# The seam between two stages of a two-layer block: tail of the gated stage and head of the next attention in one written order

## The chip, the cores and the metric

One core of one Trainium2 chip runs the whole kernel. The metric is the device time of one execution in microseconds. The profile is one execution recorded by the hardware profiler; its times are given from the start of the span.

## What is computed

The input is x of shape 8 x 256 x 128 in float32: 2048 rows, which the kernel holds as 16 tiles of 128 rows, two tiles for each of the 8 sequences. First comes a linear attention with exponential features and a layer norm, added to x. Then comes a two-layer block, whose layers are the part of interest:

```python
h = shift_token(x)                      # the upper 64 channels come from the row before
q, k, v = jnp.split(h @ wqkv, 3, axis=-1)          # 8 heads of 64
q = l2norm(q) * qs;  k = l2norm(k) * ksc
q, k = rotary_xpos(q, k)
o = local_attention(q, k, v)            # windows of 64, each sees the one before
x = x + o @ wo
h = layernorm(shift_token(x)) * lg + lb
a, g = jnp.split(h @ w1 + b1, 2, axis=-1)
x = x + (a * gelu(g)) @ w2 + b2
```

Both layers do this (`DEPTH = 2`), and a last layer norm and addition end the kernel.

## The kernel before

Each engine has a program of its own, written out in Python; semaphores order them. The stages follow each other: linear attention of all sequences, then for each layer l the local attention of 16 tiles (stage B) and the gated feed-forward of 8 sequences (stage C).

PSUM is split by hand into three buffers of two banks, `wide[0]` to `wide[2]` (128 x 1024), and two single banks, `bank[0]` and `bank[1]` (128 x 512).

**Stage B** is a software pipeline, `b_step(k)` for k from 0 to TILES + 3 on each engine. For tile i, TensorE transposes the input (`b_input_turned`, line 1432) into `wide[0]`; ScalarE copies it into `hT` with the upper half shifted by a column (`b_shifted`, 695 and 696); TensorE projects queries and keys into the halves of `wide[1]` and values into `bank[0]` (`b_project`, 1436). ScalarE squares queries and keys (703, 707), VectorE sums the squares per head (`b_squared_norms`, 1079) and multiplies by the sine table (`b_sine`); GpSimd raises the sums to the power -0.5 (460) and limits them (462). One step later VectorE multiplies by the cosine table (`b_cosine`), adds (1086) and scales by the norms (`b_normalised`, in line 830 as all products are); TensorE turns the result (`b_turned`, 1462) and makes values. Scores, softmax, weighted values and the output projection follow in steps k - 2 to k - 4. Before the change `b_queries` and `b_keys` of tile i > 0 wait until VectorE has read the tile before out of `wide[1]` (`q_rot`, `k_rot`).

**Stage C** has `c_step(m, ahead)` for sequence m, which on TensorE makes the gate half of the hidden layer of m + 1 in `wide[1]` (`c_hidden(m + 1, 1)`, 1595), the value half in `wide[0]` (`c_hidden(m + 1, 0)`), normalised input of m + 2 (`c_normed`, 1590), and the out-projection of m in `wide[2]` (1624). `ahead` says how many sequences are left to fetch. ScalarE does Gelu (777) and the affine step (783); VectorE multiplies gate and value (`c_gated`, 1164), waiting for the out-projection of m, and adds it to the stream (`c_added`, 1170). The first five steps run in a hardware loop, the last three (`BATCH - 3` on: ahead 2, 1, 0) are written out.

So at the seam between stage C of layer 0 and stage B of layer 1 each engine ended its three written steps, then ran `b_step(0)` and `b_step(1)`. After `b_step(0)` ScalarE runs a dummy Exp (line 814), which brings the table load. GpSimd has nothing at the seam but `head_norms(0)`. SyncE loaded the attention weights of layer 1 long before (line 388, issued at 318.8 us) and issues, for each tile, two copies of the values to other partitions (`values_beside`, 422).

At the seam from the first attention to layer 0 a joint order was already written out by hand (the branch `if l == 0`).

Of the kernel before, what the change touches and what calls it, by code (L numbers as in the profile page):

```python
# [17 lines left out]
P = 128  # L18
# [8 lines left out]
UPS = SEQ // P  # L27
# [61 lines left out]
def build(nc, x, Wqkv, bqkv, Wout, bout, omega, nodes, weights, wqkv, q_scale, k_scale, wo, ln_g, ln_b,  # L89
          w1, b1, w2, b2, c_rot_cos, c_rot_sin, c_masks, c_ident, c_causal, c_owner, c_node, out):  # L90
    with ExitStack() as ctx:
# [254 lines left out]
        def turn_at(g):  # L346

            return 1 if g else 2

        def flat(t):  # L350
            return t.rearrange("p a c -> p (a c)")

# [248 lines left out]
        def _(act):  # L601
            def copy(dst, src):
                return nc.scalar.activation(dst, src, ACT.Copy)  # L603
# [85 lines left out]
            for l in range(DEPTH):  # L689

                def b_shifted(i):
                    b, u = i // UPS % 2, i % UPS
                    act.wait_ge(hT_ps, l * STEPS_B + i + 1)
                    at = u * P
                    copy(hT[0:64, b, at:at + P], wide[0][0:64, 0:P]).then_inc(hT_sb, 1)
                    copy(hT[64:P, b, at + 1:at + 1 + P], wide[0][64:P, 0:P]).then_inc(hT_sb, 1)

                def b_squares_q(i):
                    m = l * STEPS_B + i
                    act.wait_ge(q_ps, m + 1)  # L700
                    if m:
                        act.wait_ge(b_ss_ready, m)
                    nc.scalar.activation(b_sq[:, 0:INNER], wide[1][:, 0:INNER], ACT.Square).then_inc(sqq_sb, 1)  # L703

                def b_squares_k(i):
                    act.wait_ge(k_ps, l * STEPS_B + i + 1)
                    nc.scalar.activation(b_sq[:, INNER:2 * INNER], wide[1][:, INNER:2 * INNER],  # L707
                                         ACT.Square).then_inc(sqk_sb, 1)

                def b_values(i):  # L710
                    m = l * STEPS_B + i
# [83 lines left out]
                if l == 0:  # L795
# [6 lines left out]
                    b_squares_k(0)  # L802
                    a_turned_out(last)
                    b_step(1)
                for k in range(0 if l else 2, TILES + 4):
                    if k == TILES + 1:
                        c_shifted(m1)
                    b_step(k)
                    if k == TILES + 2:
                        c_shifted(m1 + 1)  # L810

                        nc.scalar.activation(act_none[:], ident[:, 0:1], ACT.Gelu)
                    if l and k == 0:
                        nc.scalar.activation(act_none[:], ident[:, 0:1], ACT.Exp)

                act.wait_ge(ffn_w_loaded, (l + 1) * (FFN_LOADS * 16))
                c_affine(m1)
                c_step(m1 - 1, 3, first=True)
                with act.Fori(0, BATCH - 3) as b:
                    c_step(m1 + b, 3)  # L820
                for b in range(BATCH - 3, BATCH):
                    c_step(m1 + b, BATCH - 1 - b)


        @block.vector
        def _(dve):
# [225 lines left out]
            for l in range(DEPTH):  # L1052
# [4 lines left out]
                def b_cosine(i, a):  # L1057
                    m, at = l * STEPS_B + i, l * UPS + i % UPS
                    if a == 0 and m:
                        dve.wait_ge(rot_ready, m)  # L1060
                    here = slice(a * INNER, (a + 1) * INNER)
                    mult(b_ra[:, here].rearrange(heads, d=DIM), wide[1][:, here].rearrange(heads, d=DIM),
                         t_cos[:, at, a].unsqueeze(1).broadcast_to([P, HEADS, DIM])).then_inc(k_rot if a else q_rot, 1)

                def b_sine(i, a):
                    m, at = l * STEPS_B + i, l * UPS + i % UPS
                    if a and m:
                        dve.wait_ge(rot_sum, m)
                    here = slice(a * INNER, (a + 1) * INNER)
                    swapped = wide[1][:, here].rearrange(halves, h=HEADS, b=2)[:, :, ::-1, :]  # L1070
# [130 lines left out]
                if l == 0:  # L1201
# [16 lines left out]
                    b_sine(1, 1)  # L1218
                    b_sine(1, 0)
                    a_input2(last)  # L1220
                for k in range(0 if l else 2, TILES + 4):
                    b_step(k)
                    if k == TILES + 1:
                        c_stats(m1)
                    if k == TILES + 2:
                        c_normalised(m1)
# [3 lines left out]
                if l < DEPTH - 1:  # L1230
                    with dve.Fori(0, BATCH - 3) as b:
                        c_step(m1 + b, b, 3)
                    for b in range(BATCH - 3, BATCH):
                        c_step(m1 + b, b, BATCH - 1 - b)
# [16 lines left out]
        def _(pe):  # L1251
# [172 lines left out]
            for l in range(DEPTH):  # L1424

                def b_input_turned(i):
                    m = l * STEPS_B + i
                    pe.wait_ge(xc_ready, l * STEPS_C + i // UPS + 1)
                    if i >= 4:

                        pe.wait_ge(o_ready, m - 3)
                    T.transpose(wide[0][:, 0:P], xc[:, i], ident[:]).then_inc(hT_ps, 1)

                def b_project(i, a, out):
                    at = i % UPS * P
# [3 lines left out]
                def b_queries(i):  # L1439
                    m = l * STEPS_B + i  # L1440
                    pe.wait_ge(hT_sb, 2 * m + 2)
                    if i:

                        pe.wait_ge(q_rot, 2 * m)
                    b_project(i, 0, wide[1][:, 0:INNER]).then_inc(q_ps, 1)

                def b_keys(i):
                    if i:

                        pe.wait_ge(k_rot, 2 * (l * STEPS_B + i))  # L1450
                    b_project(i, 1, wide[1][:, INNER:2 * INNER]).then_inc(k_ps, 1)

                def b_values(i):
                    if 0 < i < 3:

                        pe.wait_ge(v_sb, l * STEPS_B + i)
                    b_project(i, 2, bank[0][:]).then_inc(v_ps, 1)

                def b_turn(i, a, out):
# [133 lines left out]
                def c_hidden(m, g):  # L1593
# [2 lines left out]
                                        c_hT[:], start=True, stop=True)  # L1596
                    last.then_inc(w1_gate_ps if g else w1_ps, 1)

                def c_step(m, ahead, first=False):
# [12 lines left out]
                    if ahead >= 2:  # L1612
                        c_normed(m + 2)
                    if ahead >= 3:
                        c_back(m + 3)
                    if not first:
                        if ahead < 1:
                            pe.wait_ge(act_ready, (m + 1) * HCH)
                        if ahead < 2:

                            pe.wait_ge(xc_ready, STEPS_C + m)
                        for u in range(UPS):
                            for c in range(HCH):
                                last = T.matmul(wide[2][:, u * CH:(u + 1) * CH], c_act[:, c, u * P:(u + 1) * P],
                                                c_w2[:, c], start=c == 0, stop=c == HCH - 1)
                        last.then_inc(w2_ps, 1)

                m1 = l * STEPS_C

                if l == 0:  # L1630

                    last = BATCH - 1
                    a_values(4 * BATCH - 1)
                    a_out(last - 1)
                    b_input_turned(0)
                    pe.wait_ge(ay_sb, last)
                    a_turned_back(last)
                    pe.wait_ge(attn_w_loaded, ATTN_LOADS * 16)
# [34 lines left out]
                for b in range(BATCH - 3, BATCH):  # L1673
                    c_step(m1 + b, BATCH - 1 - b)


# [21 lines left out]
```

## Time and profile before

| | us |
|---|---|
| median of 3 runs | 561.96 |
| lowest and highest | 561.70, 562.52 |
| profiled execution | 561.93 |
| its span, first to last instruction | 560.1 |
| matmuls busy | 511.0 (91%) |
| VectorE busy | 449.8 (80%) |
| ScalarE busy | 346.1 (62%) |
| GpSimd busy | 263.2 (47%) |

The mean granted clock of TensorE is 0.978 of full speed. Busy shares are averages over the stages; the seam of interest lies at about 350 to 371 us. A matmul in float32 is recorded as two instructions. "Idle" in a row is the time just before the group in which its engine did nothing, with the instruction whose end released it. Times of two starts on an engine can be subtracted: that is what a step cost the queue.

### The profile page before, as it was taken

What the parts mean: (1) busy time and instruction counts of PE and PEld (TensorE: products, weight loads), DVE (VectorE), ACT (ScalarE), POOL (GpSimd) and SP (SyncE); (2) the same over time, 40 slices, a digit from 0 to 9 for tenths busy, and PEclk for the clock granted to TensorE, in tenths of its full rate; (3) what the DMA queues carried; (4) which work ended last, traced back from release to release, by engine and by line L of the source; (5) the groups of instructions that cost most, each with busy time, mean ns of one, the idle gap of its engine ahead of it and who ended that gap; (6) DMA issues with size and microseconds to landing.
All of it is one profiled execution on the core that took longest, in us unless ns stands there. A gap on an engine that the chain in (4) does not pass through costs nothing.

```text
span 560.1 us, 14038 instructions
## 1 busy us (share of the span) xinstructions
PE 511.0 (91%) x5388; PEld 362.7 (65%) x5388; DVE 449.8 (80%) x913; ACT 346.1 (62%) x797; POOL 263.2 (47%) x237
## 2 busy tenths in 40 slices
PE   8799999999985799999999999769999999998982
PEld 3456666665653477777777778536777777777762
DVE  6667878977679999999998466399999999955676
ACT  4355545555442688888887754368888888875530
POOL 4587688766334442442444343044424424444455
PEclk9699999999996999999999999999999999999998
DMA  6400000000000111110111100001103201100001
GB/s 166 124 1 2 2 2 2 2 1 3 1 1 0 40 39 23 38 41 21 39 42 40 54 24 0 0 20 40 39 22 64 58 20 40 39 22 1 0 19 56
DMA packets 17226, 16.10 MB, mean 29 GB/s; under 512 B 5091, under 2 KB 12685, under 8 KB 17165
## 3 DMA queue, kind: packets, MB, share of 16 engines
q1 hardware_dynamic: 17164, 15.26, 11.4%
q8 instruction: 41, 0.67, 0.5%
q14 instruction: 21, 0.16, 0.1%
HBM read 5.69 MB, written 1.05 MB: 12 GB/s over the span
## 4 chain that ended last, share of the span: by engine, by line
PE 37%; issue 27%; POOLq 19%; POOL 10%; DVE 5%; ACT 1%; DMA 0%; SPq 0%; DVEq 0%
POOLq L461 15%; PE wide L1436 9%; PE wide L1525 5%; PE bank L1546 4%; PE wide L1462 4%; PE wide L1495 4%; PE bank L1436 4%; POOL xc L541 2%; POOLq L540 2%; POOLq L449 2%; POOL rstd L450 2%; PE bank L1513 2%; PE wide L1513 2%; PE bank L1536 2%; PE wide L1481 2%
## 5 line engine op out<-in xcount | busy, mean ns | idle before, releaser
L460 POOL TENSOR_TENSOR b_rn<-b_ss,power 128x16 f32<-128x16 f32 x32 | 94.2, 2942 | 159.8 <-DVE b_ss L1079 159.8
L460 POOL TENSOR_TENSOR a_rn<-a_ss,power 128x64 f32<-128x64 f32 x7 | 74.3, 10612 | 20.8 <-DVE a_ss L898 20.8
L1436 PE MATMUL wide<-b_wqkv,hT 128*128 128x512 f32 x128 | 69.5, 634 | 9.7 <-DVE b_ra L830 9.1
L732 ACT ACTIVATE b_p<-wide,b_mx 128x128 f32<-128x128 f32 x256 | 69.5, 390 | 4.1 <-DVE b_mx L1102 4.1
L628 ACT ACTIVATE a_exp<-wide,feat_bias 128x1024 f32<-128x1024 f32 x32 | 35.7, 1114 | 29.8 <-PE wide L1285 29.6
L1308 PE MATMUL wide<-a_f 64*128 64x128 f32 x768 | 52.6, 285 | 0.0
L1308 PEld LDWEIGHTS wide<-a_f 64*128 64x128 f32 x768 | 46.7, 192 | 6.7 <-issue 5.5
L1595 PE MATMUL wide<-c_hT,c_w 128*128 128x256 f32 x192 | 47.9, 385 | 2.6 <-ACT c_hT L783 1.8
L1079 DVE TENSOR_REDUCE b_ss<-b_sq 128x16 f32<-128x1024 f32 x32 | 39.0, 1218 | 11.7 <-ACT b_sq L707 11.7
L1102 DVE TENSOR_REDUCE b_mx<-wide 128x8 f32<-128x1024 f32 x32 | 39.1, 1223 | 8.5 <-PE wide L1495 6.3
L830 DVE TENSOR_TENSOR a_S<-wide,causal 128x1024 f32<-128x1024 f32 x32 | 39.1, 1222 | 8.3 <-PE wide L1308 7.9
L1525 PEld LDWEIGHTS wide<-b_vb,b_pT 128*64 128x64 f32 x512 | 32.2, 137 | 20.7 <-issue 18.9
L1462 PEld LDWEIGHTS wide<-ident,b_qk_rot 128*128 128x128 f32 x256 | 29.5, 141 | 24.0 <-issue 13.5
L603 ACT ACTIVATE a_S<-wide 128x512 f32<-128x512 f32 x32 | 19.2, 599 | 40.2 <-PE wide L1308 40.2
L830 DVE TENSOR_TENSOR b_rb<-wide,t_sin 128x512 f32<-128x512 f32 x64 | 40.9, 681 | 0.0
L830 DVE TENSOR_TENSOR b_ra<-wide,t_cos 128x512 f32<-128x512 f32 x64 | 40.9, 680 | 0.0
L1285 PE MATMUL wide<-a_qkT,omega_pad 64*128 64x512 f32 x128 | 37.6, 666 | 2.9 <-ACT a_exp L628 1.5
L703 ACT ACTIVATE b_sq<-wide 128x512 f32<-128x512 f32 x32 | 19.1, 598 | 33.9 <-PE wide L1436 33.9
L1595 PEld LDWEIGHTS wide<-c_hT,c_w 128*128 128x128 f32 x192 | 34.0, 190 | 9.4 <-DVE c_act L1164 3.0
L830 DVE TENSOR_TENSOR b_qk_rot<-b_ra,b_rn 128x1024 f32<-128x1024 f32 x32 | 39.8, 1242 | 0.3 <-POOL b_rn L462 0.2
L1086 DVE TENSOR_TENSOR b_ra<-b_ra,b_rb 128x1024 f32<-128x1024 f32 x32 | 38.9, 1215 | 0.2
L1462 PE MATMUL wide<-ident,b_qk_rot 128*128 128x128 f32 x256 | 33.6, 274 | 4.8 <-DVE b_qk_rot L830 4.8
(168 smaller groups left out, 1167.2 us busy)
## 6 DMA issues: line engine op xcount, KB each, us to landing
b_vb<-b_v SPq DMA_DIRECT2D x64, 130.0 KB, 2.4
b_wqkv<-L_ffn_wqkv SPq DMA_DIRECT2D x2, 768.0 KB, 5.1
result<-f_y SPq DMA_DIRECT2D x8, 128.0 KB, 1.8
c_w<-L_ffn_w SPq DMA_DIRECT2D x4, 170.5 KB
x<-L_attn_x SPq DMA_DIRECT2D x1, 512.0 KB, 5.4
b_wo<-L_ffn_wo SPq DMA_DIRECT2D x2, 256.0 KB, 5.5
x<-L_attn_x SPq DMA_DIRECT2D x2, 128.0 KB, 2.3
x<-L_attn_x SPq DMA_DIRECT2D x1, 256.0 KB, 3.1
```

Of the source, the lines that this page charges most:

```text
L460: G.tensor_tensor(out, x, power[:, 0:1].broadcast_to(list(out.shape)), ALU.pow)
L461: pool.drain()
L732: last = nc.scalar.activation(b_p[:, h], wide[2][:, h * KEYS:(h + 1) * KEYS], ACT.Exp, bias=b_mx[:, h:h + 1], scale=-1.0)
L830: return V.tensor_tensor(out, a, b, ALU.mult)
L1079: V.tensor_reduce(out=b_ss[:], in_=b_sq[:].rearrange(heads, d=DIM), axis=AXX, op=ALU.add).then_inc(b_ss_ready, 1)
L1086: V.tensor_tensor(b_ra[:], b_ra[:], b_rb[:], ALU.add).then_inc(rot_sum, 1)
L1102: V.tensor_reduce(out=b_mx[:], in_=wide[2][:].rearrange("p (h j) -> p h j", j=KEYS), axis=AXX, op=ALU.min).then_inc(mx_ready, 1)
L1308: return T.matmul(where, f[rows, r, 1, keys * P:(keys + 1) * P], f[rows, r, 0, queries * P:(queries + 1) * P], start=True, stop=True)
L1436: return T.matmul(out, hT[:, i // UPS % 2, at:at + P], b_wqkv[:, a * INNER:(a + 1) * INNER], start=True, stop=True)
L1462: last = T.transpose(out[:, c * P:(c + 1) * P], b_qk_rot[:, at:at + P], ident[:])
L1525: last = T.matmul(wide[0][w * WIN:(w + 1) * WIN, at:at + VCOL], b_pT[:, r * HP + k, w * WIN:(w + 1) * WIN], (b_vb, b_v)[w][:, u, h, :], st ...
L1595: last = T.matmul(wide[g][:, c * SEQ:(c + 1) * SEQ], c_w1[:, g, c * P:(c + 1) * P], c_hT[:], start=True, stop=True)
```

## The change

`c_step(m1 - 3)`, `c_step(m1 - 2)`, `c_step(m1 - 1)` of layer 0 and `b_step(0)`, `b_step(1)` of layer 1 are written in one order on TensorE, ScalarE and VectorE, under `if l`. GpSimd and SyncE keep their programs. The input transposes of tiles 0 and 1 of layer 1 go to the second bank of `wide[2]`, tile 0's queries to `bank[1]` and its keys to `bank[0]`. Tile 1's queries and keys no longer wait for tile 0's rotation; tile 0's values wait for the rotation of tile 0's keys, as they use the same bank. The dummy Exp stands ahead of tile 0's squares. On VectorE the last addition of the gated stage stands between tile 0's sines and its cosines.

```diff
+        def hT_home(l, i):
+            return wide[2][:, 512:512 + P] if l and i < 2 else wide[0][:, 0:P]
+
+        def qk_home(l, i, a):
+            if l and i == 0:
+                return bank[0][:] if a else bank[1][:]
+            return wide[1][:, a * INNER:(a + 1) * INNER]
...
@@ scalar @@
-                for k in range(0 if l else 2, TILES + 4):
+                if l:
+
+                    end = m1 - 1
+                    c_step(end - 2, 2)
+                    b_shifted(0)
+                    c_step(end - 1, 1)
+                    nc.scalar.activation(act_none[:], ident[:, 0:1], ACT.Exp)
+                    b_squares_q(0)
+                    b_squares_k(0)
+                    b_step(1)
+                for k in range(2, TILES + 4):
...
-                    if l and k == 0:
-                        nc.scalar.activation(act_none[:], ident[:, 0:1], ACT.Exp)
...
@@ vector @@
-                for k in range(0 if l else 2, TILES + 4):
+                if l:
+
+                    end = BATCH - 1
+                    c_step(m1 - 3, end - 2, 2)
+                    c_step(m1 - 2, end - 1, 1)
+                    b_step(0)
+                    c_step(m1 - 1, end, 0)
+                    b_step(1)
+                for k in range(2, TILES + 4):
...
@@ tensor @@
-                    if i:
+                    if i > l:
 
                         pe.wait_ge(q_rot, 2 * m)
-                    b_project(i, 0, wide[1][:, 0:INNER]).then_inc(q_ps, 1)
+                    b_project(i, 0, qk_home(l, i, 0)).then_inc(q_ps, 1)
...
                 def b_values(i):
                     if 0 < i < 3:
 
                         pe.wait_ge(v_sb, l * STEPS_B + i)
+                    elif l and i == 0:
+                        pe.wait_ge(k_rot, 2 * l * STEPS_B + 2)
...
+                def c_out(m, ahead):
+                    if ahead < 1:
+                        pe.wait_ge(act_ready, (m + 1) * HCH)
+                    if ahead < 2:
+
+                        pe.wait_ge(xc_ready, STEPS_C + m)
...
-                else:
+                if l:
+
+                    end = m1 - 1
+                    c_step(end - 2, 2)
                     pe.wait_ge(attn_w_loaded, (l + 1) * (ATTN_LOADS * 16))
-                for k in range(0 if l else 2, TILES + 4):
+                    b_input_turned(0)
+                    pe.wait_ge(fhnT_sb, end + 1)
+                    pe.wait_ge(gelu_sb, end)
+                    c_hidden(end, 1)
+                    b_queries(0)
+                    pe.wait_ge(act_ready, end * HCH)
+                    c_hidden(end, 0)
+                    c_out(end - 1, 1)
+                    b_keys(0)
+                    b_input_turned(1)
+                    c_out(end, 0)
+                    b_queries(1)
+                    b_keys(1)
+                    b_values(0)
+                    b_turned(0)
+                for k in range(2, TILES + 4):
...
-                for b in range(BATCH - 3, BATCH):
-                    c_step(m1 + b, BATCH - 1 - b)
+                if l == DEPTH - 1:
+                    for b in range(BATCH - 3, BATCH):
+                        c_step(m1 + b, BATCH - 1 - b)
```

## Rows read from the trace of the kernel before

**Rows 1.** Windows: window, length, busy (x) PE, PEld, DVE, ACT, POOL, clock, DMA, GB/s.

```profile
358.00:371.00 13.00, 7.39 (x31) 4.15 (x32) 7.87 (x11) 5.56 (x12) 3.59 (x2) 1.00 0.00 0
```

**Rows 2.** Chain that ended last, over the seam: start, length, what.

```profile
348.08 16.96 issue
365.04 2.93 POOLq L461
```

**Rows 3.** Time line of VectorE: start, length, engine, line, operation, count [idle before].

```profile
356.95 1.27 DVE L1164 SCALAR_TENSOR_TENSOR c_act<-wide,c_b,c_gelu 128x256 f32<-128x256 f32 x3 [2.67 <-PE wide L1624]
358.13 0.41 DVE L1170 TENSOR_TENSOR xc<-xc,wide 128x256 f32<-128x256 f32 x1
360.30 0.42 DVE L1170 TENSOR_TENSOR xc<-xc,wide 128x256 f32<-128x256 f32 x1 [1.76 <-PE wide L1624]
363.78 1.22 DVE L1079 TENSOR_REDUCE b_ss<-b_sq 128x16 f32<-128x1024 f32 x1 [3.06 <-ACT b_sq L707]
364.91 1.28 DVE L830 TENSOR_TENSOR b_rb<-wide,t_sin 128x512 f32<-128x512 f32 x2
366.11 1.28 DVE L830 TENSOR_TENSOR b_ra<-wide,t_cos 128x512 f32<-128x512 f32 x2
367.49 1.23 DVE L1086 TENSOR_TENSOR b_ra<-b_ra,b_rb 128x1024 f32<-128x1024 f32 x1
368.92 1.23 DVE L830 TENSOR_TENSOR b_qk_rot<-b_ra,b_rn 128x1024 f32<-128x1024 f32 x1 [0.20 <-POOL b_rn L462]
...
374.71 1.21 DVE L1086 TENSOR_TENSOR b_ra<-b_ra,b_rb 128x1024 f32<-128x1024 f32 x1
375.96 1.22 DVE L830 TENSOR_TENSOR b_qk_rot<-b_ra,b_rn 128x1024 f32<-128x1024 f32 x1
```

**Rows 4.** Time line of TensorE, matmuls (PE) and one weight load (PEld).

```profile
349.53 1.56 PE L1595 MATMUL wide<-c_hT,c_w 128*128 128x256 f32 x6 [0.22 <-DVE c_act L1164]
350.93 0.38 PE L1590 MATMUL bank<-ident,c_hn 128*128 128x128 f32 x2
351.14 1.50 PE L1624 MATMUL wide<-c_w,c_act 128*128 128x128 f32 x12
352.48 3.09 PE L1595 MATMUL wide<-c_hT,c_w 128*128 128x256 f32 x12
354.01 1.16 PEld L1595 LDWEIGHTS wide<-c_hT,c_w 128*128 128x128 f32 x6 [0.47 <-DVE c_act L1164]
355.41 1.50 PE L1624 MATMUL wide<-c_w,c_act 128*128 128x128 f32 x12
358.68 1.58 PE L1624 MATMUL wide<-c_w,c_act 128*128 128x128 f32 x12 [1.77 <-DVE xc L1170]
361.03 1.98 PE L1436 MATMUL wide<-b_wqkv,hT 128*128 128x512 f32 x4 [0.66 <-ACT hT L603]
362.85 0.27 PE L1432 MATMUL wide<-ident,xc 128*128 128x128 f32 x1
```

**Rows 5.** Time line of ScalarE.

```profile
354.05 1.21 ACT L777 ACTIVATE c_gelu<-wide,c_b 128x256 f32<-128x256 f32 x3 [2.14 <-DVE c_act L1164]
362.19 0.60 ACT L703 ACTIVATE b_sq<-wide 128x512 f32<-128x512 f32 x1 [1.22 <-PE wide L1436]
363.05 0.60 ACT L707 ACTIVATE b_sq<-wide 128x512 f32<-128x512 f32 x1 [0.26 <-PE wide L1436]
363.66 1.28 ACT L814 ACT_TABLE_LOAD   x1
364.96 0.20 ACT L814 ACTIVATE act_none<-ident 128x1 f32<-128x1 f32 x1
...
369.78 0.60 ACT L603 ACTIVATE b_v<-bank 128x512 f32<-128x512 f32 x1 [0.26 <-PE bank L1436]
```

**Rows 6.** Windows, in the seam of the first layer (columns as in rows 1).

```profile
174.00:176.00 2.00, 0.00 (x0) 0.00 (x0) 2.00 (x6) 0.00 (x0) 1.53 (x4) 0.50 0.00 0
```

**Rows 7.** Time line of TensorE there: queries and keys of tile 1.

```profile
176.09 3.75 PE L1436 MATMUL wide<-b_wqkv,hT 128*128 128x512 f32 x4 [3.87 <-DVE b_ra L830]
```

More of the change, by code:

```diff
@@ L694, in b_shifted @@
                     at = u * P
-                    copy(hT[0:64, b, at:at + P], wide[0][0:64, 0:P]).then_inc(hT_sb, 1)
-                    copy(hT[64:P, b, at + 1:at + 1 + P], wide[0][64:P, 0:P]).then_inc(hT_sb, 1)
+                    copy(hT[0:64, b, at:at + P], hT_home(l, i)[0:64]).then_inc(hT_sb, 1)
+                    copy(hT[64:P, b, at + 1:at + 1 + P], hT_home(l, i)[64:P]).then_inc(hT_sb, 1)
                 def b_squares_q(i):
@@ L702, in b_squares_q @@
                         act.wait_ge(b_ss_ready, m)
[L703 removed]
+                    nc.scalar.activation(b_sq[:, 0:INNER], qk_home(l, i, 0), ACT.Square).then_inc(sqq_sb, 1)
                 def b_squares_k(i):
                     act.wait_ge(k_ps, l * STEPS_B + i + 1)
[L707 to L708 removed]
+                    nc.scalar.activation(b_sq[:, INNER:2 * INNER], qk_home(l, i, 1), ACT.Square).then_inc(sqk_sb, 1)
                 def b_values(i):
@@ L1061, in b_cosine @@
                     here = slice(a * INNER, (a + 1) * INNER)
-                    mult(b_ra[:, here].rearrange(heads, d=DIM), wide[1][:, here].rearrange(heads, d=DIM),
+                    mult(b_ra[:, here].rearrange(heads, d=DIM), qk_home(l, i, a).rearrange(heads, d=DIM),
                          t_cos[:, at, a].unsqueeze(1).broadcast_to([P, HEADS, DIM])).then_inc(k_rot if a else q_rot, 1)
@@ L1069, in b_sine @@
                     here = slice(a * INNER, (a + 1) * INNER)
-                    swapped = wide[1][:, here].rearrange(halves, h=HEADS, b=2)[:, :, ::-1, :]
+                    swapped = qk_home(l, i, a).rearrange(halves, h=HEADS, b=2)[:, :, ::-1, :]
                     mult(b_rb[:, here].rearrange(halves, h=HEADS, b=2), swapped,
@@ L1232, in _ @@
                         c_step(m1 + b, b, 3)
-                    for b in range(BATCH - 3, BATCH):
-                        c_step(m1 + b, b, BATCH - 1 - b)
                 else:
@@ L1431, in b_input_turned @@
                         pe.wait_ge(o_ready, m - 3)
-                    T.transpose(wide[0][:, 0:P], xc[:, i], ident[:]).then_inc(hT_ps, 1)
+                    T.transpose(hT_home(l, i), xc[:, i], ident[:]).then_inc(hT_ps, 1)
                 def b_project(i, a, out):
@@ L1441, in b_queries @@
                     pe.wait_ge(hT_sb, 2 * m + 2)
-                    if i:
+                    if i > l:
                         pe.wait_ge(q_rot, 2 * m)
-                    b_project(i, 0, wide[1][:, 0:INNER]).then_inc(q_ps, 1)
+                    b_project(i, 0, qk_home(l, i, 0)).then_inc(q_ps, 1)
                 def b_keys(i):
-                    if i:
+                    if i > l:
                         pe.wait_ge(k_rot, 2 * (l * STEPS_B + i))
-                    b_project(i, 1, wide[1][:, INNER:2 * INNER]).then_inc(k_ps, 1)
+                    b_project(i, 1, qk_home(l, i, 1)).then_inc(k_ps, 1)
                 def b_values(i):
@@ L1597, in c_hidden @@
                     last.then_inc(w1_gate_ps if g else w1_ps, 1)
+                def c_out(m, ahead):
[3 more added lines that the diff above has]
+                        pe.wait_ge(xc_ready, STEPS_C + m)
+                    for u in range(UPS):
+                        for c in range(HCH):
+                            last = T.matmul(wide[2][:, u * CH:(u + 1) * CH], c_act[:, c, u * P:(u + 1) * P],
+                                            c_w2[:, c], start=c == 0, stop=c == HCH - 1)
+                    last.then_inc(w2_ps, 1)
                 def c_step(m, ahead, first=False):
@@ L1616, in c_step @@
                     if not first:
[L1617 to L1626, printed above, removed]
+                        c_out(m, ahead)
                 m1 = l * STEPS_C
@@ L1672, in _ @@
                     c_step(m1 + b, 3)
-                for b in range(BATCH - 3, BATCH):
-                    c_step(m1 + b, BATCH - 1 - b)
+                if l == DEPTH - 1:
+                    for b in range(BATCH - 3, BATCH):
+                        c_step(m1 + b, BATCH - 1 - b)
 _INS = ['L0_attn_x', 'L0_attn_Wqkv', 'L0_attn_bqkv', 'L0_attn_Wout', 'L0_attn_bout', 'L0_attn_omega',
```

## The prediction

> **What bounds the kernel now.** I first read the windows by stage, then the chain that ended last, then the time line of each engine over the seam between the first gated stage and the second local attention. In the 13 us from 358 us on, matmuls are busy for 7.39 us and GpSimd for 3.59 us, and the granted clock stays at 1.00, the 2.4 GHz level [rows 1]. So nothing is saturated there: it is a chain of short steps, each waiting for the one before. The chain view says which: it has nothing but "issue" from 348.08 us for 16.96 us, then GpSimd's powers for tile 0, 2.93 us [rows 2]. That "issue" is GpSimd with nothing to do until it gets tile 0's squared norms, so what sets the time is how soon those norms are made. The time lines fill the stretch in. VectorE gates sequence 7 at 356.95 us, makes tile 0's squared norms at 363.78 us and scales its rotated queries and keys at 368.92 us [rows 3]. From there VectorE is the queue that sets the pace: 368.92, 374.71 and 375.96 us are starts in a row of operations with no idle time noted before the later ones [rows 3], and every later tile follows from it. TensorE in the seam: out-projection of sequence 6 at 355.41, a wait of 1.77 us, out-projection of 7 at 358.68, tile 0's queries and keys from 361.03 us after 0.66 us of waiting for the shifted copy [rows 4]. The reader is to see that tile 0's front (transpose, copy, queries, keys, squares) starts only when sequence 7 is quite done, though it needs sequence 0 alone.
>
> I name the steps by what they make: H7g and H7 are the gate and value halves of the hidden layer of sequence 7, O5, O6, O7 the out-projections.
>
> **The change, part by part.** The same instructions run before and after; only order, waits and PSUM homes differ. So the sum is that of one path: from O5 to tile 0's scaling on VectorE.
>
> (1) Start of the path. Up to O5 (351.14 us) nothing is touched; the next matmul can start 1.34 us later, at 352.48 us [rows 4].
>
> (2) On TensorE the order is now: transpose of tile 0, H7g, queries of tile 0, H7, O6, keys of tile 0, transpose of tile 1, O7, queries and keys of tile 1, values of tile 0. Ahead of O6 stand one transpose and one projection more. The transpose costs 0.11 to 0.21 us: two of the same size take 351.14 - 350.93 = 0.21 us together, and 0.21 us would be one with its weight load uncovered [rows 4]. A projection costs 0.91 us: two take 362.85 - 361.03 = 1.82 us [rows 4]. Against that, H7 stood 354.01 - 352.48 = 1.53 us behind H7g as its weight load began at 354.01 us [rows 4], since it waited for the gate of sequence 6; six such matmuls without a wait take 350.93 - 349.53 = 1.40 us [rows 4]. Now the queries cover that wait: 0.13 us less. Sum: 0.89 to 0.99 us, I take 0.93. O6 starts at 355.41 + 0.93 = 356.34 us.
>
> (3) VectorE gates sequence 7 1.54 us after O6 starts (356.95 - 355.41) and adds sequence 6 1.18 us after that, for 0.41 us [rows 3, 4]: 357.88, 359.06, free at 359.47 us.
>
> (4) Keys of tile 0 follow O6 after 1.34 us: 357.68 us. The squares of a projection start 362.19 - 361.03 = 1.16 us after it [rows 4, 5]: 358.84 us; squared norms start 363.78 - 363.05 = 0.73 us after the squares of the keys [rows 3, 5]: 359.57 us. VectorE is free by then, 0.10 us before. The squared norms come at 359.57 instead of 363.78 us: 4.2 us earlier.
>
> (5) From the squared norms to the scaling there are two bounds. GpSimd's: as now, 368.92 - 363.78 = 5.14 us. VectorE's: squared norms 1.13, two sines 1.20, the addition of sequence 7, which now stands here (0.33 to 0.41 us), two cosines with the wait for the sum 1.38, sum to scaling 1.25 (375.96 - 374.71, where GpSimd isn't late) [rows 3]. That is 5.29 to 5.37 us; VectorE's bound is last by about 0.2 us. Scaling starts at 359.57 + 5.33 = 364.90 instead of 368.92 us: **4.0 us earlier**.
>
> (6) What is hidden. For tile 0's shifted copies TensorE now stands idle 0.66 us [rows 4]; H7g (1.40 us) covers them. H7g ends near 354.1 us, and Gelu of sequence 7, 1.21 us [rows 5], near 355.3. The table load for Exp and its dummy take 365.07 - 363.66 = 1.41 us to the next operation [rows 5], so ScalarE is ready for the queries' squares (0.60 us) at 356.7 us and for the keys' at 357.3 us, 1.5 us before they are there; a load with more than 2.9 us to the next operation would cost the path its excess. The Trainium skill (ScalarE: Activation LUTs, What ACT_TABLE_LOAD costs) counts a switch as a load of 1283 ns and a drain of 1380 ns; the trace agrees on the load and shows no such drain, its next operation starting at 364.96 us [rows 5]. By the Trainium skill's figure the cover of 2.9 us would be used up to some 0.1 us, and a term of 0 to 0.1 us would stand here, 557.9 to 558.0 us; by the trace it is 0.
>
> (7) Waits. O7 waits for the addition of sequence 6 (done 359.47) and starts 0.14 us later, as now (358.68 after 358.13 + 0.41) [rows 3, 4], at 359.61; VectorE's addition of sequence 7, 1.62 us after that (360.30 - 358.68), is possible at 361.23, while its sines end at 361.90, so cosines behind it don't wait. The queries and keys of tile 1 lose their wait for tile 0's rotation, since tile 0 lies in the two single banks. In its place the values of tile 0 wait for tile 0's cosine of the keys (363.6 us by step 5) to free the bank; behind them on TensorE is the turning of tile 0, which waits for the end of the scaling at 366.1 us; values take 0.91 us, so 1.6 us are to spare. The turning's other wait, for sequence 7's addition, is over at 362.3 us. GpSimd has no instruction moved; SyncE's transfers of values beside tile 0 wait for the value copy, which comes earlier too, and its layer-2 feed-forward loads stand at tile 8.
>
> (8) Other homes. Queries and keys written to a single bank: no row shows it for them. The nearest: ScalarE read 128 x 512 from a single bank in 0.60 us, as it read the same from half of a wide buffer [rows 5]. So I take 0, with 0.2 us either way over the operations of ScalarE and VectorE that read them.
>
> From tile 0's scaling on, VectorE, TensorE and GpSimd have the order of now, fed by nothing tied to a fixed time, so the 4.0 us should reach the end whole. Profiled execution: 561.93 us for a span of 560.1 us. Span 556.1, time 561.93 - 4.0 = **557.9 us**. The median of runs, 561.96, is the same number within 0.03.
>
> Bounds of the sum: step 2 from 0.1 less to 0.1 more; step 5 by GpSimd's bound 0.2 more gain; step 8 0.2 either way; an uncovered weight load at each of the five new neighbours on TensorE, 0.1 us each, 0.5 less gain; spread of the runs 0.8. Gain 3.2 to 4.8 us, 557.1 to 558.7 us.
>
> **Rivals.**
> A: the clock. In the seam between the stages of the first layer the clock was at 0.50, the 1.2 GHz level [rows 6], and the projections of tile 1 took 3.75 us [rows 7] where in this seam they take 1.98 [rows 4]. Against it: this seam had 5.6 idle us in 13 and kept 1.00 [rows 1], and the new order has less. The page TensorE: Matmul & The Clock Gate of the Trainium skill (Part 1) makes the clock follow TensorE's activity, which is for the change. If it falls there: tile 1's projections end at 364.7 (359.61 + 1.34 + 3.75), tile 0's values (half as much) at 366.6, its turning starts 0.5 us late and, eight transposes at 0.11 us each, takes 0.9 more; with O7 and tile 0's keys slow too, another 1.0 at most. Gain left 1.6 to 2.6 us: 559.3 to 560.3 us. Chance 7%.
> B: no gain. Another queue is last at tile 1 or 2, so the steady part starts where it did: a transfer or weight load. For it: none of the waits that I list is for a DMA; the weights' loads and the value transfers are far from last. 561.9 us, 4%.
> C, slower: the shift brings a fall of the clock into the tile loop, where TensorE is the bound. A stretch at 1.2 GHz loses half its length. It must cover 10.2 us there to eat 4.0 and 1.1 us more: from that length on the kernel is slower by over 0.2%. Twice that gives 568 us. Rows of the first seam show a fall, but only after idle stretches, and the loop has none. Chance 3%.
> D: the change doesn't do what it says, as a wait that I take for harmless (values behind the keys' cosine, or the addition of 7 behind O7) is last. Each us by which it overruns costs one; overrun of 1 to 3 us: 558.9 to 560.9 us, 5%.
>
> **How the numbers follow.** Forecast 81%: 557.9 us. D to 559.3 and the edge of A take the range's top; the low end is the sum's bound. Range 557.1 to 559.3. 0.2% is 1.1 us, about what a measurement of this kernel can tell from no change. Faster by more (below 560.8): forecast, A, nearly all of D: 93%. Within: B: 4%. Slower: C: 3%.
>
> **What would show it.** Right: squared norms of tile 0 near 359.6 us, scaling near 364.9, GpSimd idle 4 us less, "issue" of 16.96 near 12.8; tile 1's projections with no wait; O6 about 0.9 us later than now, ahead of keys; table load with idle time behind it; every later tile 4.0 us earlier, also the last. Wrong: idle time before the turning of tile 0 that ends with TensorE's own values; a clock under 1.00 between 352 and 375 us; a table load that ends after 358 us; or a lead of 4 us at tile 1 which is smaller at the end.

## The result

| | before | after |
|---|---|---|
| median of 6 runs, us | 562.24 | 558.05 |
| lowest and highest | 561.69, 563.10 | 556.63, 559.45 |
| profiled execution | 561.93 | 557.89 |
| its span | 560.1 | 556.1 |

The ratio, after over before, is 0.9922 with a 95% interval of 0.9902 to 0.9941: 4.4 us less, 3.3 to 5.5. Between the two medians it is 4.2 us. The forecast was 557.9 us with a range of 557.1 to 559.3. The time came out almost to the digit, but the next sections show that part of this agreement is luck: three pieces of +1.3, +4.3 and -1.6 us make up the 4.0 of the two profiles, where the prediction had one piece of 4.0.

### The profile page after: what moved, and what is told of

Its sections match the earlier page's. It is cut to its first block, busy times and chain, and to the rows that moved or that the text cites. A ratio compares the mean times of both kernels' runs of the same rounds, so it can differ in the third digit from the quotient of the medians.

```text
span 556.1 us, 14038 instructions
## 1 busy us (share of the span) xinstructions
PE 508.3 (91%) x5388; PEld 362.1 (65%) x5388; DVE 449.7 (81%) x913; ACT 345.9 (62%) x797; POOL 264.0 (47%) x237
## 4 chain that ended last, share of the span: by engine, by line
PE 37%; issue 26%; POOLq 20%; POOL 10%; DVE 5%; ACT 1%; DMA 0%; DVEq 0%; SPq 0%
POOLq L469 15%; PE wide L1458 9%; PE wide L1549 5%; PE bank L1570 4%; PE wide L1519 4%; PE wide L1486 4%; PE bank L1458 4%; POOL xc L549 2%; POOLq L457 2%; POOLq L548 2%; POOL rstd L458 2%; PE bank L1537 2%; PE bank L1560 2%; PE wide L1537 2%; PE wide L1505 2%
## 5 line engine op out<-in xcount | busy, mean ns | idle before, releaser
L1458 PE MATMUL wide<-b_wqkv,hT 128*128 128x512 f32 x124 | 68.0, 638 | 6.2 <-DVE b_ra L846 6.2
L846 DVE TENSOR_TENSOR b_ra<-wide,t_cos 128x512 f32<-128x512 f32 x62 | 39.6, 680 | 0.0
L846 DVE TENSOR_TENSOR b_rb<-wide,t_sin 128x512 f32<-128x512 f32 x62 | 39.6, 681 | 0.0
L1307 PE MATMUL wide<-a_qkT,omega_pad 64*128 64x512 f32 x128 | 35.7, 635 | 2.9 <-ACT a_exp L636 1.5
```

Of the source, the lines that this page charges most:

```text
L846: return V.tensor_tensor(out, a, b, ALU.mult)
L1458: return T.matmul(out, hT[:, i // UPS % 2, at:at + P], b_wqkv[:, a * INNER:(a + 1) * INNER], start=True, stop=True)
```

## The profile after

Line numbers behind the helpers are shifted (460 is 468, 462 is 470, 603 is 611, 707 is 715, 830 is 846, 1079 is 1095, 1086 is 1102, 1164 is 1180, 1170 is 1186, 1436 is 1458, 1462 is 1486, 1595 is 1619, 1624 is 1631); in the experiments they can be up to 6 higher still. The chain of waits over the seam, which answers to [rows 2]:

```profile
346.76 12.32 issue
359.09 2.93 POOLq L469
...
362.15 1.07 POOLq L531
```

GpSimd's time with nothing to do is 12.32 us instead of 16.96, with 12.8 forecast. VectorE's time line, which answers to [rows 3] (start, length, what, count, idle before):

```profile
351.37 1.26 DVE L1180 SCALAR_TENSOR_TENSOR c_act<-wide,c_b,c_gelu 128x256 f32<-128x256 f32 x3 [2.25 <-PE wide L1631]
...
356.27 1.27 DVE L1180 SCALAR_TENSOR_TENSOR c_act<-wide,c_b,c_gelu 128x256 f32<-128x256 f32 x3 [3.30 <-PE wide L1631]
357.45 0.41 DVE L1186 TENSOR_TENSOR xc<-xc,wide 128x256 f32<-128x256 f32 x1
357.82 1.22 DVE L1095 TENSOR_REDUCE b_ss<-b_sq 128x16 f32<-128x1024 f32 x1
358.96 1.28 DVE L846 TENSOR_TENSOR b_rb<-bank,t_sin 128x512 f32<-128x512 f32 x2
360.15 0.41 DVE L1186 TENSOR_TENSOR xc<-xc,wide 128x256 f32<-128x256 f32 x1
360.48 1.28 DVE L846 TENSOR_TENSOR b_ra<-bank,t_cos 128x512 f32<-128x512 f32 x2
361.87 1.23 DVE L1102 TENSOR_TENSOR b_ra<-b_ra,b_rb 128x1024 f32<-128x1024 f32 x1
363.30 1.23 DVE L846 TENSOR_TENSOR b_qk_rot<-b_ra,b_rn 128x1024 f32<-128x1024 f32 x1 [0.20 <-POOL b_rn L470]
...
368.83 1.23 DVE L1118 TENSOR_REDUCE b_mx<-wide 128x8 f32<-128x1024 f32 x1 [0.79 <-PE wide L1519]
```

From the squared norms to the scaling VectorE has no idle time noted but the last 0.20 us, in which it waits for GpSimd. The scaling is at 363.30 us where it was at 368.92: 5.62 us earlier, more than forecast. But the gating of sequence 6, which the change doesn't touch, is at 351.37 us here and was at 352.69 before (that row follows). So 1.32 us came from ahead of the seam, and the seam itself gave 4.30.

```profile
352.69 1.27 DVE L1164 SCALAR_TENSOR_TENSOR c_act<-wide,c_b,c_gelu 128x256 f32<-128x256 f32 x3 [2.25 <-PE wide L1624]
```

The chain of waits shows where the 1.32 us arose. One of GpSimd's powers in the first attention starts at 68.15 us before (first fence) and at 66.83 us after (second fence). So the whole difference is there by 68 us, long ahead of the change:

```profile
68.15 10.59 POOLq L461
```

```profile
66.83 10.59 POOLq L469
```

TensorE's time line after, which answers to [rows 4]:

```profile
349.83 1.50 PE L1631 MATMUL wide<-c_w,c_act 128*128 128x128 f32 x12
351.17 0.27 PE L1454 MATMUL wide<-ident,xc 128*128 128x128 f32 x1
351.28 1.46 PE L1619 MATMUL wide<-c_hT,c_w 128*128 128x256 f32 x6
352.57 1.02 PE L1458 MATMUL bank<-b_wqkv,hT 128*128 128x512 f32 x2
353.43 1.46 PE L1619 MATMUL wide<-c_hT,c_w 128*128 128x256 f32 x6
354.73 1.50 PE L1631 MATMUL wide<-c_w,c_act 128*128 128x128 f32 x12
356.06 1.02 PE L1458 MATMUL bank<-b_wqkv,hT 128*128 128x512 f32 x2
...
358.01 1.58 PE L1631 MATMUL wide<-c_w,c_act 128*128 128x128 f32 x12 [0.81 <-DVE xc L1186]
359.42 1.88 PE L1458 MATMUL wide<-b_wqkv,hT 128*128 128x512 f32 x4
361.82 1.12 PE L1458 MATMUL bank<-b_wqkv,hT 128*128 128x512 f32 x2 [0.52 <-DVE b_ra L846]
364.58 1.09 PE L1486 MATMUL wide<-ident,b_qk_rot 128*128 128x128 f32 x8 [1.63 <-DVE b_qk_rot L846]
...
366.84 1.92 PE L1519 MATMUL wide<-b_kT,b_qT 64*64 64x128 f32 x32
```

The order is that of the diff. Tile 1's projections (359.42) have no wait left; the values (361.82) wait 0.52 us for the bank and are done well before the turning at 364.58 may start. The last row is the surprise: the scores of tile 0 take 1.92 us. The windows show the granted clock there (columns as in rows 1):

```profile
365.00:366.00 1.00, 0.78 (x8) 0.54 (x5) 1.00 (x2) 0.73 (x2) 0.26 (x1) 1.00 0.96 200
366.00:367.00 1.00, 0.59 (x8) 0.40 (x12) 1.00 (x3) 0.78 (x3) 1.00 (x1) 0.65 0.03 6
367.00:368.00 1.00, 1.00 (x28) 1.00 (x24) 1.00 (x2) 0.00 (x0) 1.00 (x1) 0.50 0.05 16
```

The granted clock falls from 1.00 to 0.50, from the 2.4 to the 1.2 GHz level, and is back at 1.00 by 370 us. The profile before had 1.00 throughout this stretch.

## How a profile of this kernel is measured here

Every profile is cut at four points of VectorE, so that the change is told apart from the clock:

- **G**: start of the gating of sequence 6, the last step that the change leaves in its place;
- **M**: from G to the scaling of tile 0 (the seam);
- **H**: from the scaling of tile 0 to that of tile 2 (the head of the tile loop);
- **R**: from there to the start of VectorE's last normalisation.

| kernel | G | M | H | R | M+H+R | clock at its lowest in M, H (2 us windows) | median us (runs) |
|---|---|---|---|---|---|---|---|
| before | 352.69 | 16.23 | 14.65 | 172.08 | 202.96 | 1.00 | 562.24 (6) |
| before, again | 352.75 | 16.23 | 15.68 | 172.08 | 203.99 | 0.50 | 563.03 (1) |
| after | 351.37 | 11.93 | 16.21 | 172.08 | 200.22 | 0.50 | 558.05 (6) |
| after, again | 352.68 | 11.93 | 14.65 | 172.08 | 198.66 | 1.00 | 558.13 (5) |
| after, third | 352.00 | 11.93 | 16.28 | 172.08 | 200.29 | 0.50 | 558.58 (1) |
| tile 1 waits | 351.65 | 11.93 | 14.64 | 172.05 | 198.62 | 1.00 | 556.52 (4) |
| warm | 352.95 | 11.93 | 14.65 | 172.04 | 198.62 | 1.00 | 557.33 (4) |
| addition first | 352.57 | 13.73 | 16.03 | 172.07 | 201.83 | 0.50 | 560.85 (10) |
| keys late | 351.93 | 15.28 | 14.65 | 172.08 | 202.01 | 1.00 | 561.72 (10) |
| more loads | 352.02 | 13.68 | 15.84 | 172.07 | 201.59 | 0.50 | 560.20 (6) |
| addition between | 352.65 | 11.65 | 14.64 | 172.04 | 198.33 | 1.00 | 557.13 (4) |
| early | 354.82 | 10.52 | 16.53 | 172.05 | 199.10 | 0.50 | 556.96 (5) |
| early, warm | 352.13 | 10.71 | 17.85 | 172.05 | 200.61 | 0.52 | 558.73 (6) |
| packed | 353.04 | 10.52 | 14.64 | 172.06 | 197.22 | 1.00 | 556.11 (5) |

R is 172.04 to 172.08 us in all fourteen: what the seam gives reaches the end whole. M repeats to the digit for one kernel. H is 14.65 us when the clock stays up and 1.0 to 1.6 more in the before and after kernels when it falls. In addition first, where H is 16.03, the clock was under 1.00 from 364 to 372 us, about twice as long as in the others. G moves by over 3 us from profile to profile, though no version changes anything ahead of it. The granted clock between 8 and 45 us differs from profile to profile too, but it doesn't order these starts: with more loads it was 1.00 throughout and G is 352.02, in the first profile of the changed kernel it was 0.89 between 20 and 35 us and G is 351.37.

## The experiments

### The changed and the old kernel again

No edit. The changed kernel was run again for times and a profile, and a third time for a profile; so was the kernel before.

> The changed kernel once more, to tell what belongs to the change from what belongs to one execution. Two measures are taken of every profile: M, from VectorE's gating of sequence 6 (the last untouched step) to tile 0's scaling, 16.23 us before the change and 11.93 after; and N, from the same start to VectorE's last normalisation, 202.96 before and 200.22 after. Theory (the path decides M, the clock of TensorE the rest): M is 11.9 again within 0.1; N is 200.2 if the clock falls in the first tiles again and near 198.7 if it doesn't. Rival (the 1.5 us given back between tile 0 and tile 2 are a fixed cost of the new order): N is 200.2 whatever the clock does. Time: 556.5 to 559.5 us.

> The changed kernel a third time, for one more profile. M 11.93 again. N is 198.66 if the clock stays at 1.00 in tiles 0 to 2 and some 200.2 if it falls there.

> The kernel before once more, for a second profile. M 16.23 again and N 202.96, if the clock stays at 1.00 behind the seam as it did. If N is larger by about 1.5 with the clock down in tiles 0 to 2, the fall of the clock is no property of the new order.

Measured: M 11.93 three times, 16.23 twice. M+H+R was 198.66 without a fall of the clock and 200.22 and 200.29 with one. The old kernel had one too the second time, and lost 1.03 us. The ratio of the second set was 0.9924 (0.9909 to 0.9939). One window over the same stretch of the changed kernel again (first row) and of the old kernel again (second row):

```profile
362.00:376.00 14.00, 10.06 (x108) 6.10 (x106) 13.18 (x16) 8.95 (x24) 6.88 (x5) 1.00 0.17 37
```

```profile
362.00:376.00 14.00, 9.55 (x59) 4.80 (x58) 11.19 (x14) 6.89 (x15) 6.77 (x4) 0.88 0.09 20
```

What follows: M belongs to the change, 16.23 - 11.93 = 4.30 us. The clock's fall belongs to the execution; the rival that 1.5 us are a fixed cost of the new order is out. That the fall is no property of the new order holds as far as one execution of the old kernel can show it. How often either kernel has it isn't known from five profiles.

### Tile 1 waits again

```diff
-                    if i > l:
+                    if i:
                         pe.wait_ge(q_rot, 2 * m)
...
-                    if i > l:
+                    if i:
                         pe.wait_ge(k_rot, 2 * (l * STEPS_B + i))
```

> The waits of tile 1's queries and keys for tile 0's rotation are put back, all else is as changed. Theory: tile 0's front is the whole gain, so M stays at 11.9 and the time at the changed kernel's, within 0.5 us; tile 1's projections start some 1.5 us later, behind VectorE's cosines, which still end 1.5 us before VectorE wants tile 1's squares. Rival (the early projections of tile 1 carry the gain): the steady tiles come 1 us or more later.

```profile
361.60 1.95 PE L1458 MATMUL wide<-b_wqkv,hT 128*128 128x512 f32 x4 [1.73 <-DVE b_ra L846]
...
364.86 1.09 PE L1486 MATMUL wide<-ident,b_qk_rot 128*128 128x128 f32 x8 [0.45 <-DVE b_qk_rot L846]
```

Tile 1's projections waited 1.73 us and were followed by the values, and the turning of tile 0 still had 0.45 us of idle time ahead of it. M and H are those of the changed kernel without a fall of the clock. The median, 556.52 us, is 1.5 us under the changed kernel's, where a difference of at most 0.5 was expected; its ratio of 0.9905 (0.9888 to 0.9923) overlaps the changed kernel's, so the two aren't told apart. So the lifted waits of tile 1 are worth nothing in M and H: the gain is all tile 0's front.

### The addition ahead of the squared norms

```diff
-                    b_step(0)
                     c_step(m1 - 1, end, 0)
+                    b_step(0)
                     b_step(1)
```

> VectorE adds sequence 7 to the stream ahead of tile 0's squared norms, all else is as changed. Theory: the addition waits for the out-projection of 7, some 1.7 us after the gating of 7 is over, so squared norms start 2.2 us later (360.0 for 357.8 in the changed profile), M grows from 11.9 to about 14.0 and the time by 1.8 to 2.2 us to near 560. Rival (tile 0's front isn't what sets the time): time unchanged at 558.

```profile
360.82 0.42 DVE L1186 TENSOR_TENSOR xc<-xc,wide 128x256 f32<-128x256 f32 x1 [1.76 <-PE wide L1631]
361.16 1.21 DVE L1095 TENSOR_REDUCE b_ss<-b_sq 128x16 f32<-128x1024 f32 x1
```

VectorE stood 1.76 us for the out-projection of sequence 7. M grew by 1.80 us, where 2.1 was expected; the addition that goes ahead no longer stands in between, which gives 0.3 back. The median grew to 560.85, by 2.8 us where 1.8 to 2.2 was expected (ratio 0.9976, 0.9967 to 0.9986). This profile had the longest fall of the clock, with H at 16.03; that falls make the rest of the 2.8 isn't shown. The place of one 0.4 us addition in VectorE's queue is worth 1.8 of the 4.3 us.

### The keys behind the last out-projection

```diff
-                    b_keys(0)
                     b_input_turned(1)
                     c_out(end, 0)
+                    b_keys(0)
```

> TensorE makes the keys of tile 0 behind the out-projection of sequence 7 instead of ahead of it, all else is as changed. Theory: keys start where tile 1's queries start now, 3.3 us later (359.4 for 356.1), squared norms with them at about 361, M grows to about 15.1 and the time by 3 us to near 561: three quarters of the gain is this one place. Rival: time unchanged at 558.

```profile
361.74 1.22 DVE L1095 TENSOR_REDUCE b_ss<-b_sq 128x16 f32<-128x1024 f32 x1 [3.32 <-ACT b_sq L715]
```

M is 15.28: 3.35 us more, with 3.2 expected. VectorE stands 3.32 us for the squares. The median is 561.72 and the ratio 0.9994 (0.9978 to 1.0010): no gain is left that can be measured, where 561 was expected. The profile leaves 202.96 - 202.01 = 0.95 us. This shows the step: the keys ahead of the last out-projection carry 3.35 of the 4.30 us.

### Two more table loads

```diff
                     nc.scalar.activation(act_none[:], ident[:, 0:1], ACT.Exp)
+                    nc.scalar.activation(act_spare[:, 0:1], ident[:, 0:1], ACT.Gelu)
+                    nc.scalar.activation(act_spare[:, 1:2], ident[:, 0:1], ACT.Exp)
                     b_squares_q(0)
```

> Two more table loads (a dummy Gelu and a dummy Exp) ahead of tile 0's squares. Each costs ScalarE some 1.4 us; it idled 1.15 us ahead of the keys' squares. Theory: the queries' squares start 2.8 us later (358.2 for 355.4), the keys' at 358.7 for 357.1, squared norms 1.6 us later; M grows by 1.5 to 1.7 to 13.5 and the time by 1.6 to near 559.7. If a load had a drain of 1.38 us as well, M would grow by 4.4 us more or less. Rival (ScalarE has room to spare): time unchanged at 558.

```profile
354.65 1.28 ACT L819 ACT_TABLE_LOAD   x1
355.94 0.20 ACT L819 ACTIVATE act_none<-ident 128x1 f32<-128x1 f32 x1
356.15 1.28 ACT L820 ACT_TABLE_LOAD   x1
357.44 0.20 ACT L820 ACTIVATE act_spare<-ident 128x1 f32<-128x1 f32 x1
357.65 1.28 ACT L821 ACT_TABLE_LOAD   x1
```

The loads start 1.50 us apart, so each costs its 1.28 us and the dummy's 0.2, and no drain on top. M grew by 1.75 us, where 1.5 to 1.7 was expected and 4.4 with drains; the median grew to 560.20 (ratio 0.9963, 0.9950 to 0.9976), with a fall of the clock in this profile too. Of 3.0 us added, 1.75 reached the path: the one load of the changed kernel lies hidden, and ScalarE had 1.25 us more to spare than that.

### The addition between sum and scaling

```diff
                     b_step(0)
+                    b_cosine(0, 0)
+                    b_cosine(0, 1)
+                    b_rotated(0)
                     c_step(m1 - 1, end, 0)
-                    b_step(1)
+                    b_normalised(0)
+                    b_squared_norms(1)
+                    b_sine(1, 1)
+                    b_sine(1, 0)
```

> The changed kernel with one move on VectorE: the addition of sequence 7 stands between tile 0's sum and its scaling, not between sines and cosines. In the changed kernel GpSimd's second operation lasted 1.02 us instead of 0.25 and ended 0.10 us behind VectorE's sum, so VectorE waited 0.20 us. Theory (GpSimd is held while VectorE adds two operands from SBUF): the sum ends 0.33 us earlier, GpSimd's operation with it, 0.7 us long, and the addition fills the wait: M 11.65 and the time 0.3 us less. Rival (GpSimd's operation just took long by itself): it lasts 1.02 us again, M 11.9.

GpSimd's second operation and VectorE's sum, in the changed kernel (first fence, the sum stands above at 361.87) and in this one (second):

```profile
362.18 1.02 POOL L470 TENSOR_SCALAR b_rn<-b_rn 128x16 f32<-128x16 f32 x1 [0.17 <-issue]
```

```profile
362.83 1.23 DVE L1102 TENSOR_TENSOR b_ra<-b_ra,b_rb 128x1024 f32<-128x1024 f32 x1
363.97 0.41 DVE L1186 TENSOR_TENSOR xc<-xc,wide 128x256 f32<-128x256 f32 x1
...
363.47 0.69 POOL L470 TENSOR_SCALAR b_rn<-b_rn 128x16 f32<-128x16 f32 x1 [0.17 <-issue]
```

GpSimd's operation ends at 363.20 in the one and 364.16 in the other; VectorE's sum ends at 363.10 and 364.06. Both times it ends 0.10 us behind the sum, whenever it began; the rival, that it lasts 1.02 us by itself, is out. M is 11.65, as expected. The time, 557.13 us, ratio 0.9907 (0.9882 to 0.9931), can't be told from the changed kernel's.

### Products of zeros against the fall of the clock

```diff
                     b_values(0)
+                    for _ in range(2):
+                        T.matmul(wide[0][:, 512:1024], zeros[:, 0:P], zeros[:], start=True, stop=True)
                     b_turned(0)
```

> The changed kernel with two products of zeros (128 x 512, 1.7 us of TensorE in all) between tile 0's values and its turning, into a half of a wide buffer that nobody holds; TensorE stood idle there for 1.63 us. Theory (a fall of the clock after the seam, in some executions, gives back part of the gain): M stays at 11.9 to 12.0; the granted clock is 1.00 from the seam to tile 3 and N is 198.7; the time is 0.3 to 1 us under the changed kernel's 558.1 and its spread smaller. Rival (the fall doesn't depend on that idle time): times as before, 556.6 to 559.5 us.

M 11.93, H 14.65, clock 1.00; median 557.33 us, 556.65 to 557.86, ratio 0.9907 (0.9890 to 0.9924). As the changed kernel itself had one profile in three without a fall, and its ratio overlaps this one, the run doesn't settle whether filling the idle 1.63 us prevents the fall. It does show that the products cost nothing there.

### Keys earlier still, and packed

Three edits on the changed kernel (early), and a fourth on TensorE (packed):

```diff
@@ tensor @@
                     b_queries(0)
+                    b_keys(0)
                     pe.wait_ge(act_ready, end * HCH)
                     c_hidden(end, 0)
                     c_out(end - 1, 1)
-                    b_keys(0)
@@ scalar @@
-                    nc.scalar.activation(act_none[:], ident[:, 0:1], ACT.Exp)
                     b_squares_q(0)
                     b_squares_k(0)
+                    nc.scalar.activation(act_none[:], ident[:, 0:1], ACT.Exp)
@@ vector: step 6 behind tile 0's squared norms and sines, @@
@@ step 7 between tile 0's sum and its scaling @@
+                    b_step(0)
                     c_step(m1 - 2, end - 1, 1)
-                    b_step(0)
+                    b_cosine(0, 0)
+                    b_cosine(0, 1)
+                    b_rotated(0)
                     c_step(m1 - 1, end, 0)
...
@@ tensor, packed only @@
                     b_input_turned(1)
-                    c_out(end, 0)
+                    pe.wait_ge(gelu_sb, end + 1)
                     b_queries(1)
                     b_keys(1)
+                    c_out(end, 0)
```

> A step further in the same direction: keys of tile 0 right behind its queries, its squares ahead of the table load, squared norms and sines ahead of the gating of sequence 7 (VectorE idled 3.3 us there), and the addition of 7 between tile 0's sum and its scaling. Theory: squared norms at 355.2 on the changed profile's clock, gating of 7 at 357.5 for 356.3, scaling at 361.9 for 363.3: M near 10.5, the steady tiles 1.2 us earlier as tile 1's squares are then last, time near 556.9. Rival (VectorE's or TensorE's order of the seam is used up: the later gating delays everything behind it): M at 11.9 or above, time 558 or above.

> The version before this one with the two products of zeros between tile 0's values and its turning. Here TensorE has hardly any idle time at that place, so the products stand in the way: they delay the turning of tile 0 by up to 1.7 us. Theory: scores of tile 0 come later, but VectorE needs them only after tile 1's cosines, 4 us on; N is 0 to 0.8 us above the version without them, clock at 1.00. Time 556.5 to 558. Rival (fall of the clock costs more than the products): under the version without them.

> The earlier-keys version with one more move: TensorE projects queries and keys of tile 1 ahead of the out-projection of sequence 7, in the 2.06 us for which it waited there. Theory: M stays at 10.5; the squares of tile 1 are no longer last, so from tile 0's scaling to tile 2's it is 14.65 us again, if the clock stays up; N near 197.3, time 1.3 us under the changed kernel's 558.1, near 556.5, with less spread as the longest idle time is gone. Rival (the out-projection of 7, now some 0.3 us later, holds tile 0's turning or the scaling): M over 10.9.

Early: M 10.52 as expected. In its profile TensorE stood 2.06 us for the last out-projection and the clock was at 0.50 behind it, so that tile 1's projections took 3.19 us and VectorE stood 1.86 us for their squares:

```profile
362.71 1.99 PE L1637 MATMUL wide<-c_w,c_act 128*128 128x128 f32 x12 [2.06 <-DVE xc L1186]
364.49 3.19 PE L1464 MATMUL wide<-b_wqkv,hT 128*128 128x512 f32 x4
```

Its median is 556.96 us, as expected, and its times spread from 555.71 to 560.21 us (ratio 0.9898, 0.9880 to 0.9916). With the products of zeros the median was 558.73 us (0.9930, 0.9911 to 0.9949); the two intervals just overlap. In that profile the clock fell ahead of the products, at the same wait, and they then stood in front of tile 0's turning (H 17.85). M+H+R is 1.51 us longer, where 0 to 0.8 with the clock at 1.00 was expected. Packed puts tile 1's projections into that wait:

```profile
359.62 1.96 PE L1464 MATMUL wide<-b_wqkv,hT 128*128 128x512 f32 x4 [0.75 <-ACT hT L611]
361.41 1.50 PE L1637 MATMUL wide<-c_w,c_act 128*128 128x128 f32 x12
```

The idle 2.06 us are 0.75, M is 10.52, H 14.64, M+H+R 197.22 with 197.3 expected. The median of 5 is 556.11 us, 554.57 to 556.54, ratio 0.9869 (0.9850 to 0.9889) against the kernel before. This interval lies below the changed kernel's two (0.9902 to 0.9941 and 0.9909 to 0.9939), each against the old kernel's runs of its own set: about 3.0 us by the ratios, 1.9 by the medians. The profiles without a fall give 198.66 - 197.22 = 1.44 us; what the rest is wasn't traced. It is the fastest version of this study. One profile without a fall does not show that it has fewer of them.

## Why the prediction came out, point by point

**The bound.** Right: tile 0's front sets the time, and what lies behind tile 2 takes the same time to 0.04 us in every kernel.

**Steps 1 and 2.** The next matmul came 1.34 us after the out-projection of 5, as read. The added delay of the out-projection of 6 was put at 0.93 us; it is (354.73 - 349.83) less what it was from rows of before, 355.41 - 351.14 [rows 4]: 4.90 - 4.27 = 0.63. The projection was oversized by 0.05 us (0.86 instead of 0.91), each half of the hidden layer by 0.1 (1.29 and 1.30 instead of 1.40), since I took starts that followed a wait. The row that I called one without a wait has 0.22 us of idle time ahead of it [rows 4]: there the first weight load began at 349.52 us, with the matmul (349.53), while in the changed kernel it began at 351.17, ahead of the matmul at 351.28.

**Steps 3 and 4.** Gating 1.54 us after the out-projection's start and addition 1.18 us later: exact. Keys 1.33 us after the out-projection, their squares 1.06 us later where 1.16 was read after a wait, squared norms 0.70 us after those for 0.73. With step 2 the squared norms came 4.64 us earlier from G, not 4.2.

**Step 5.** The term that was undersized: 5.48 us from squared norms to scaling, not 5.33. The step took VectorE's 1.25 us from sum to scaling from a tile "where GpSimd isn't late" and weighed it against GpSimd's own chain as if that were a fixed 5.14 us. It isn't: its last operation is held until VectorE's sum is over, so the two bounds add. The term "sum to scaling 1.25" measured 363.30 - 361.87 = 1.43. The addition between sum and scaling showed it. Sum of the seam: 4.64 - 0.34 = 4.30 us where 4.0 was forecast: an oversized delay in step 2 and an undersized step 5, in part against each other.

**Step 6.** Right in kind. ScalarE idled 1.15 us ahead of the keys' squares; 1.5 was worked out. The gain of 0 for ScalarE's part holds only with that cover, as the two more loads show. The Trainium skill (ScalarE: Activation LUTs, What ACT_TABLE_LOAD costs) has a drain of 1380 ns behind the load; three loads in a row, 1.50 us apart, leave no room for it here.

**Steps 7 and 8.** Right. Values and turning of tile 0 had their cover (1.63 us of idle time before the turning, 1.6 forecast). VectorE's two sines from a single bank took 1.28 us, as from the wide buffer [rows 3].

**The rivals.** B (no gain) and D (a harmless wait is last) are out by M and R. A had 7%. It has happened, though not in the seam: the clock fell just behind it, in two of three profiles of the changed kernel, and took 1.56 and 1.63 us, so that 2.7 of the 4.3 us were left behind tile 2. C had the place right, the head of the tile loop, and not the length: the fall lasts some 3 us in the two kernels and not 10. Its words that the loop has no idle stretches were wrong too: in the profile before TensorE waits 1.15 us ahead of tile 1's turning, at 377.24 us. My argument that the new order has less idle time than the old, and the old kept 1.00 [rows 1], was a conclusion from a single execution; the second profile of the old kernel had the fall. Two of the prediction's own signs of being wrong came with it: a clock under 1.00 between 352 and 375 us, and a lead that is 5.6 us at tile 0 and 4.1 at the end.

**The number.** 4.04 us between the two profiled executions are 1.32 from ahead of G, 4.30 from the seam, and 1.56 given back in H. That the forecast of 4.0 hit is luck: the two pieces that it didn't have nearly cancel. The second is the clock's. The first is perhaps in part the clock's, which was 0.87 from 8 to 20 us and 0.76 from 20 to 35 before, and 1.00 and 0.89 after; but the starts G don't follow the clock from profile to profile, so its cause stays open. The seam's 4.30 alone would have been in the range as well. What the ratio can carry is 3.3 to 5.5 us, and the 4.30 lies in it, as does the prediction's 4.0. One slip in the sum of the bounds: steps 2, 5 and 8 allow 0.5 us more gain, 1.3 with the spread of the runs, and neither gives the 4.8 us at its upper end.

## What to carry to other kernels

Where a stage ends in a chain of waits and the next one needs only data that are long finished, put the new stage's first producer into the old chain ahead of its last waits, and look for the one place that carries the gain: here the keys ahead of the last out-projection (3.35 of 4.30 us) and one 0.4 us addition kept out of their way (1.80). Each was taken back alone and they overlap, so the two figures don't add up. Cut two profiles at a point ahead of the change before comparing them: an untouched part can differ by as much as the change is worth. When an operation is moved to another place, look also at what runs on the other engines there, as with GpSimd under VectorE's sum.

## What the runs showed of the hardware

- GpSimd's second operation on 128 x 16 takes 0.25 us at tile 1 in every profile, but 0.69 us or 1.02 us where it begins within VectorE's sum of two operands from SBUF, and then ends 0.10 to 0.11 us after the sum. In the packed version it ran beside VectorE's cosines, which read one operand from PSUM, and took 0.25 us.
- TensorE's granted clock falls to 0.50 for about 3 us in the first tiles behind the seam in some executions and not in others of the same kernel with the same order and the same idle time of 1.63 us ahead of it (H 14.65 or 16.2 to 16.3). What decides it was not found.
- The start of the untouched gating of sequence 6 lay between 351.37 and 354.82 us over fourteen profiles.
